# Linear attention: the rotation's sums moved from VectorE to GpSimd, and the order of work on three engines changed

**Profile.** How to read it: one execution, slowest core, us unless ns; L and a number is a source line. 1 busy time by engine, 2 the same in 40 slices (tenths; PEclk the granted TensorE clock), 3 DMA queues, 4 the chain that set the end, 5 groups by cost and what they waited for, 6 DMA issues and landing times. The chain is left out here.

```text
span 833.9 us, 14593 instructions
## 1 busy us (share of the span) xinstructions
PE 744.0 (89%) x4860; PEld 488.3 (59%) x4860; DVE 610.8 (73%) x1404; ACT 423.7 (51%) x767; POOL 440.1 (53%) x450
## 2 busy tenths in 40 slices
PE   5789999986998978989989999999999999787887
PEld 3445555554897758955654555555655645334776
DVE  2699998865866746849667777788777777867574
ACT  1344444413436653334755657575756656363663
POOL 3554445403434843530675849486675849473344
PEclk9899999988999998999999999999999999999899
DMA  5310000002000001000000000000000000000012
GB/s 210 99 38 2 0 0 2 2 2 57 1 2 17 1 2 41 2 0 1 1 1 2 1 2 1 1 0 1 0 0 2 1 2 1 1 1 1 0 40 63
DMA packets 18660, 12.52 MB, mean 15 GB/s; under 512 B 4434, under 2 KB 17473, under 8 KB 18474
## 3 DMA queue, kind: packets, MB, share of 16 engines
q1 hardware_dynamic: 18218, 11.65, 4.6%
q0 software_dynamic: 384, 0.13, 0.1%
HBM read 9.53 MB, written 2.11 MB: 14 GB/s over the span
## 5 line engine op out<-in xcount | busy, mean ns | idle before, releaser
L1999 DVE TENSOR_REDUCE a_top<-a_ps_m 128x1 f32<-128x512 f32 x240 | 156.1, 664 | 54.7 <-PE a_ps_m L1740 54.1
L1910 ACT ACTIVATE a_expo<-a_ps_s 128x512 f32<-128x512 f32 x256 | 148.7, 603 | 77.4 <-PE a_ps_s L1750 72.9
L1689 POOL TENSOR_TENSOR a_expo_sum<-a_expo_sum,a_expo 128x512 f32<-128x512 f32 x106 | 139.2, 1313 | 16.4 <-ACT a_expo L1910 5.9
L1749 PE MATMUL a_ps_s<-a_q_both,a_key_hi 128*128 128x512 f32 x256 | 110.6, 432 | 3.3 <-ACT a_expo L1910 2.9
L1740 PE MATMUL a_ps_m<-a_key_hi,a_q_hi 128*128 128x512 f32 x240 | 99.3, 414 | 12.5 <-DVE a_top L1999 9.6
L1689 POOL TENSOR_TENSOR a_expo_sum<-a_expo 128x512 f32<-128x512 f32 x53 | 68.9, 1301 | 72.2 <-ACT a_expo L1910 72.1
L1750 PE MATMUL a_ps_s<-a_q_hi,a_key_lo 128*128 128x512 f32 x256 | 102.1, 399 | 0.0
L809 DVE TENSOR_TENSOR masked<-ps_e,causal 128x512 f32<-128x512 f32 x128 | 79.2, 680 | 11.4 <-PE ps_e L582 11.3
L1749 PEld LDWEIGHTS a_ps_s<-a_q_both,a_key_hi 128*128 128x128 f32 x256 | 48.7, 190 | 54.5 <-ACT a_expo L1910 40.6
L1968 DVE RECIPROCAL a_total<-a_total 128x64 f32<-128x64 f32 x128 | 66.6, 532 | 9.8 <-ACT a_total L1899 9.8
L1740 PEld LDWEIGHTS a_ps_m<-a_key_hi,a_q_hi 128*128 128x128 f32 x240 | 45.6, 190 | 38.3 <-DVE a_top L1999 18.8
(11 more groups left out here) (364 smaller groups left out, 1577.8 us busy)
## 6 DMA issues: line engine op xcount, KB each, us to landing
x<-in_L_attn_x_dram SPq DMA_DIRECT2D x8, 256.0 KB, 2.9
gates<-gate_scratch SPq DMA_DIRECT2D x1, 2048.0 KB, 7.3
out_dram<-x SPq DMA_DIRECT2D x8, 256.0 KB, 2.3
wmod<-in_L_wmod_dram SPq DMA_DIRECT2D x2, 384.0 KB, 3.9
f_wo<-in_L_attn_W_O_dram SPq DMA_DIRECT2D x1, 512.0 KB
z_w<-in_L_ffn_w_dram SPq DMA_DIRECT2D x2, 256.0 KB
cos<-in_cos_dram SPq DMA_DIRECT2D x1, 256.0 KB
sin<-in_sin_dram SPq DMA_DIRECT2D x1, 256.0 KB
```

What stands on the lines that cost most here:

```text
L1689: eng.tensor_tensor(expo_sum[:, h % RING, :], expo[:, h % RING, 0, :] if t == 1 else expo_sum[:, h % RING, :], expo[:, h % RING, t, :], AL ...
L1749: eng.matmul(ps_s[n % 2][:, :], key_hi[:, p, t * P:(t + 1) * P], q_both[:, p, h, :], start=True, stop=False)
L1910: eng.activation(expo[:, h % RING, t, :], ps_s[n % 2][:, :], ACT.Exp, scale=SCALE).then_inc(expo_done, 1)
L1999: eng.tensor_reduce(top[:, n:n + 1], rough_bank(n, back is None)[:, :], AX.X, ALU.max).then_inc(top_done, 1)
```

**Timings so far.**

| | before |
|---|---|
| time, median of 3 runs | 833.02 us |
| the profiled execution's own time | 835.72 us |
| its span | 833.9 us |
| busy in the span: PE / DVE / ACT / POOL | 744.0 / 610.8 / 423.7 / 440.1 us |
| VectorE's busy time from 90 to 130 us | 37.01 of 40 us |
| TensorE's in the same stretch (granted clock 1.00) | 36.74 of 40 us |
| GpSimd's in the same stretch | 19.46 of 40 us |
| the gating of the output, L816, first and last start | 47.5 and 184.9 us |

**Task.**

```python
q = jax.nn.silu(x @ Wq)
k = jax.nn.silu(x @ Wk)
v = x @ Wv
...
q = _rope(q)          # _rope(t): t * cos + rot * sin, rot = halves of a head swapped, with a sign
k = _rope(k)
energy = jnp.einsum('bhnd,bhmd->bhnm', q, k)
mask = jnp.tril(jnp.ones((n, n), dtype=energy.dtype))
energy = energy * mask
out = jnp.einsum('bhnm,bhmd->bhnd', energy, v)
...
gate = jax.nn.sigmoid(x @ Wg1 @ Wg2)
out = out * gate
...
out = (out - mu) / jnp.sqrt(var + EPS) * ln_w + ln_b
return out @ Wo
```

**Modification.** The sum `rot = t * cos + swapped * sin` of query and key is issued on GpSimd, behind the product by the sine, and no more on VectorE. On GpSimd the query's product by the cosine goes ahead of the late norm's small operations, and the first norm's ahead of `place_values`. On TensorE `energy` of chunk 1 goes ahead of the query's projection. On VectorE `masks` of chunk 1 goes ahead of the late statistics, the swaps of halves ahead of the late shift, `norm_stats` ahead of `masks` of chunk 3, and `normalise` ahead of `gate_out`.

```diff
@@ GpSimd
-                def by_sine(s, i):
+                def by_sine(s, p, i, before):
                     name = "qk"[i]
                     eng.wait_ge(swapped, 2 * s + i + 1)
                     eng.tensor_tensor(act[name + "_rot"][:, :], act[name + "_rot"][:, :], sin[:, :], ALU.mult).then_inc(sin_done, 1)
+                    rot = (qr, kr)[i][p]
+                    eng.wait_ge(cos_done, 2 * s + i + 1)
+                    eng.wait_ge(sin_done, 2 * s + i + 1)
+                    if before is not None:
+                        eng.wait_ge(energy_done, before * 16 + 16)
+                        eng.wait_ge(av_done, before * T + T)
+                    eng.tensor_tensor(rot[:, :], act[name + "_cos"][:, :], act[name + "_rot"][:, :], ALU.add).then_inc(rot_done, 1)
...
                 def step(s, front, late, ahead, p):
                     if late is not None:
                         gate_output(late)
+                    if front is not None:
+                        by_cosine(front, 0)
                     if late is not None:
                         late_rstd(late)
                     if front is not None:
-                        by_cosine(front, 0)
                         by_cosine(front, 1)
-                        by_sine(front, 0)
-                        by_sine(front, 1)
+                        by_sine(front, 1 - p, 0, late)
+                        by_sine(front, 1 - p, 1, late)
+                    if ahead is not None:
+                        w.norm_rstd(eng, k, ahead)
                     if front is not None:
                         place_values(front, 1 - p)
-                    if ahead is not None:
-                        w.norm_rstd(eng, k, ahead)
...
                 by_cosine(0, 0)
-                by_sine(0, 0)
+                by_sine(0, 0, 0, None)
                 by_cosine(0, 1)
-                by_sine(0, 1)
+                by_sine(0, 0, 1, None)
@@ TensorE
+                    energy(s, p, 1)
                     if front is not None:
                         project(front, Q)
-                    energy(s, p, 1)
                     values(s, p, 0)
@@ VectorE
-                def rotate(s, p, i):
-                    name = "qk"[i]
-                    eng.wait_ge(cos_done, 2 * s + i + 1)
-                    eng.wait_ge(sin_done, 2 * s + i + 1)
-                    rot = (qr, kr)[i][p]
-                    eng.tensor_tensor(rot[:, :], act[name + "_cos"][:, :], act[name + "_rot"][:, :], ALU.add).then_inc(rot_done, 1)
...
+                    masks(s, 1, late)
                     if late is not None:
                         late_stats(late)
-                    masks(s, 1, late)
-                    if late is not None:
-                        late_shift(late)
                     if front is not None:
                         swap_halves(front, 0)
                         swap_halves(front, 1)
+                    if late is not None:
+                        late_shift(late)
                     masks(s, 2, late)
-                    if front is not None:
-                        rotate(front, 1 - p, 0)
-                        rotate(front, 1 - p, 1)
+                    if ahead is not None:
+                        w.norm_stats(eng, k, ahead)
                     if front is None:
                         fold.vector_meet(eng)
                     masks(s, 3, late)
-                    if ahead is not None:
-                        w.norm_stats(eng, k, ahead)
                     if late is not None:
                         add_out(late)
-                    gate_out(s, p)
                     if ahead is not None:
                         normalise(ahead)
+                    gate_out(s, p)
                     if front is not None:
                         keep_sums(front, 1 - p)
...
                 w.norm_stats(eng, k, 1)
-                rotate(0, 0, 0)
-                rotate(0, 0, 1)
                 normalise(1)
```

**Effect.** The edit cost 0.52% of the run time.

The changed kernel took 838.41 us (median of 7 runs, 837.09 to 840.26), beside 833.02 us for the kernel before (7 runs, 831.3 to 835.3): ratio 1.0052, 95% interval 1.003 to 1.0073, which is 2.5 to 6.1 us more. 825.1 us was forecast.

The account below looks back on a forecast made before the run. VectorE was taken to bound the step, TensorE nearly equal, giving 17.8 us a step: six steps save 9.0 us, step 0 perhaps 0.8, the prologue costs 1.9; net 7.9 us gives 825.1 us, range 820.5 to 831.0.

Parts of the forecast that it names:

- VectorE bounds the step: In the stage from 50 to 170 us VectorE, busy 37.0 of 40 us, sets the step; gain capped at about 1.6 us.
- About 17.6 us of work and short waits are left: On VectorE, per step, after the two sums' 1.7 us go; pauses only for GpSimd's norm, 0.48 us, and energies, 0.42 us.
- TensorE without its two pauses needs 17.7 us: Per step, without 1.12 us waiting for normalised rows and 0.49 us for masks, TensorE becomes an equal bound.
- The late norm, the key's cosine, both sines and sums and the next norm take 9.0 us on GpSimd: GpSimd's chain starts after late statistics, about 6.1 us into the step, ends near 15.1 us and nearly binds at 17.4 us.
- The load of some 12.5 us a step: GpSimd's whole work per step with two more operations like its 1.28 us product; claimed not to bind.
- Step 0 gains 0.8 us: The first step of the stage was to become perhaps 0.8 us shorter, besides 9.0 us over six steps.
- Ahead of the first step the sums cost 1.9 us: Before the first energy nothing overlaps: two sums take 2.6 us on GpSimd in place of VectorE's 0.7 us.
- The way to the other side: Key's sum ends later, TensorE stands at key's transposes, GpSimd's loop exceeds 19.6 us a step: 837 us; slower given 0.07.

**Why the prediction was wrong.**

The forecast was 825.1 us, 1% faster; the kernel became 0.5% slower, 838.41 beside 833.02 us. The main cause is the new place of the late statistics on VectorE, behind the masks of chunk 1. With that one order put back, all else as changed, the kernel took 827.66 us, by the ratio (0.9947) 0.5% less than the kernel before. A smaller part, 1.8 us, is lost ahead of the first step, as forecast.

- *VectorE bounds the step, so 1.7 us less work on it makes the step up to 1.6 us shorter.* This step failed first. VectorE was busy 37 of 40 us, but it was not what the step waited for. With the two sums alone moved to GpSimd a step (the mean of four, from the gating of step 1 to that of step 5) took 19.29 us as before, and VectorE waited 1.96 us for the energies of chunk 3, where it had waited 0.42 us with the sums in place. TensorE came to those energies at the end of 4.5 us of unbroken work, which began when the masks of chunk 1 were done. The sums had stood in a gap.
- *About 17.6 us of work and short waits are left, and VectorE pauses only for GpSimd's norm and for the last energies.* The waits were taken over from the old order, and this was the costliest error. The energies of chunk 1 may not start until the masks of chunk 0 are all read. In the kernel before, the late statistics lay between the masks of the two chunks, and even behind them VectorE waited, a pause that the prediction passed over:

```profile
91.65 0.87 DVE L226 BATCH_NORM_STATS2 stats<-ps_t 128x6 f32<-128x128 f32 x4
...
93.34 2.48 DVE L809 TENSOR_TENSOR masked<-ps_e,causal 128x512 f32<-128x512 f32 x4 [0.29 <-PE ps_e L582]
```

The change puts the masks side by side and lays bare the turn-round of these PSUM banks, from the last mask of one chunk to the first energies of the next: VectorE waits 1.21 us in each step. The late statistics also end later, and with them the start of GpSimd's chain behind them. With the order put back a step took 18.54 instead of 19.60 us. That the place of the statistics costs this is shown; how it divides between VectorE's wait and the later start of GpSimd's chain is not, since one edit undoes both.
- *TensorE without its two pauses needs 17.7 us, an equal bound.* Its two pauses went, but three others came, 1.46 us together where the two had been 1.61 us.
- *The late norm, the key's cosine, both sines and sums and the next norm take 9.0 us on GpSimd, and the norm ends near 15.1 us into the step.* Counted from the start of the masks of chunk 0, the length was about right, 9.6 us from the late statistics to the end of the next norm; its start was wrong, at 7.5 in place of 6.1 us, mostly by the wait just named. It ended 17.1 us into the step, 0.1 us after VectorE was ready for it. The load of some 12.5 us a step was put too high: it was 22.84 us in 40, which is 11.2 us.
- *Left out: what GpSimd does to VectorE.* The late shift took 1.23 instead of 0.15 us, beside the key's product on GpSimd. Written as four operations that were not held, the step took 19.51 us and the kernel 838.94 us: the time went to the wait for GpSimd's norm. It is not the cause.
- *Step 0 gains 0.8 us.* It lost: from its first masks to its gating it took 16.5 us before and 17.2 us after.
- *Ahead of the first step the sums cost 1.9 us.* Right: the first masks came 1.78 us later. With these two sums on VectorE again they came 1.2 us earlier than in the changed kernel, and the kernel took 836.56 us.
- *The way to the other side, given a chance of 0.07: TensorE stands at the key's transposes, a step loses 0.3 us, and the time is 837 us.* Its numbers are near (0.31 us a step, 838.41 us), but by luck, for TensorE came to the transposes in a middle step with no wait. The other half of it, the loop over GpSimd, the norm and the gating, is near: GpSimd's norm ended last in the changed step, 0.1 us behind VectorE's own row, and at 18.5 us this loop is what the kernel with the statistics put back runs into.

By the two factors, a step took 19.29 us in the old orders with the sums on either engine, 20.72 us in the new orders with the sums on VectorE, 19.60 us as changed, and 18.54 us as changed but with the statistics between the masks. The sums' move pays only where the orders let it. Among the new orders the place of the statistics alone costs 1.06 us a step; the others were not tried one by one.

**What to carry to other kernels.**

An engine that is 93% busy need not be the bound: look which wait ends at each place in its row, and before taking work off it ask what it would do in the free time. A short wait behind the work to be removed (0.42 us behind 1.7 us of sums) can mean that the work stands in a gap. And before two uses of the same PSUM banks are put side by side, look for the wait that ties the second to the end of the first; an independent operation between them is not in the way, it covers the turn-round.

**What the runs showed of the hardware.**

A tiny operation of VectorE can be held for the length of one of GpSimd's. The timeline of VectorE has the shift from 99.31 us for 1.23 us, that of GpSimd the key's product by the cosine from 99.25 for 1.27 us: the two end within 0.02 us of each other. Over the eight sequences the shift's median was 150 ns before and 1,224 ns after, with the same four elements a partition; the new orders alone, with the sums on VectorE, had 1,223 ns. The hold came with the time at which the shift is issued, just behind the start of that product, and went with its form: as four operations with one tensor and a scalar column, at the same time beside the same product, each took about 0.2 us. The Trainium skill, page "SBUF — State Buffer", section "Who interferes with whom", says that a VectorE instruction with two inputs in SBUF contends with a GpSimd instruction that reads SBUF, that what they share is an exclusive lock, and that the order of issue decides which one is blocked. The trace agrees, in the times just given. The masks, which read one tensor from PSUM and one from SBUF, took 2.45 to 2.49 us for four, with GpSimd at work or not. The hold goes the other way as well: GpSimd's four copies of the values took 1.79 us in the kernel before, where they ran beside VectorE's sum of the key, and 1.01 us in the changed kernel.
